# A gated two-layer block, second pass: the attention mask is written into PSUM by VectorE and ScalarE instead of by TensorE

## The edit

`max_pair`'s two banks are filled with the mask by a VectorE copy (`seed_max`) and `exp_pair`'s by a ScalarE copy (`seed_exp`), each from one 128x128 bf16 tile broadcast over 8 heads. The matmuls then all accumulate on what lies there. The transposed mask comes from one transpose more, beside those of the shift, and one ScalarE copy brings both to SBUF, 640 columns instead of 512. The two matmuls that add the shift go behind the scores of their `fill`. Before the pass, four matmuls write the four banks once. VectorE takes the first maximum, the attention normalisation, the mask and U earlier in its step. GpSimd makes the masked copies UM ahead of its other element-wise work; TensorE waits for UM (`m_made`) ahead of fill(0) of the next step, and the input transposes wait for `qk_read` instead. Pass A passes no mask and keeps its order.

```diff
@@ buffers
-        sh_T = [sb(f"sh_T{n}", [P, 4 * P], BF16)[:, :] for n in range(2)]
+        sh_mask_T = [sb(f"sh_T{n}", [P, 5 * P], BF16)[:, :] for n in range(2)]
+        sh_T = [t[:, 0:4 * P] for t in sh_mask_T]
+        mask_T = [t[:, 4 * P:5 * P] for t in sh_mask_T]
@@ GpSimd step_b: the masked copies, moved from the end to here; they give qk_read
+                if live(1):
+                    s = (k + 1) % RING
+                    pool.wait_ge(u_made, 1)
+                    pool.sem_inc(u_made, -1)
+                    pool.sem_inc(qk_read, 1)
+                    mine(nc.gpsimd.tensor_scalar(UM[s][:, :, 0, :], U[s][:, :, :], heads_eo[:, 0:1], 0.0,
+                                                 ALU.mult, ALU.add))
+                    nc.gpsimd.tensor_scalar(UM[s][:, :, 1, :], U[s][:, :, :], heads_eo[:, 1:2], 0.0,
+                                            ALU.mult, ALU.add).then_inc(m_made, 1)
                 if live(0):
                     mine(nc.gpsimd.tensor_tensor(xs(i), xs(i), bo_bc[:, :], ALU.add))
...
@@ ScalarE
+            def seed_exp(ring):
+                nc.scalar.activation(exp_pair[:, :, :, :].rearrange("p i h t -> p (i h) t"),
+                                     mask_T[ring].rearrange("p (o t) -> p o t", o=1).broadcast_to([P, H // 2, P]),
+                                     ACT.Copy).then_inc(exp_seeded, 1)
+            def exp_settled(n):
+                act.wait_ge(scores, 1)
+                act.sem_inc(scores, -1)
+                nc.scalar.activation(a_probs[n], exp_pair[:, :, :, :].rearrange("p i h t -> p (i h) t"), ACT.Exp,
+                                     scale=SCALE).then_inc(act_own, 1)
+            def probs_settled():
+                act.wait_ge(act_own, 1)
+                act.sem_inc(act_own, -1)
+                act.sem_inc(probs_made, 1)
             def step_b(i, k, live):
                 odd = k % 2 == 1
                 if live(-2):
-                    exp_pair_of(1)
+                    exp_settled(1)
                 if live(-1):
                     act.wait_ge(shift_Td, 1)
                     act.sem_inc(shift_Td, -1)
-                    nc.scalar.activation(sh_T[(k + 1) % 2], bank_tb[1][:, 0:4 * P], ACT.Copy).then_inc(shift_out, 1)
+                    nc.scalar.activation(sh_mask_T[(k + 1) % 2], bank_tb[1][:, 0:5 * P], ACT.Copy).then_inc(shift_out, 1)
+                if live(-2):
+                    probs_settled()
+                    seed_exp(k % 2)
...
                 if live(-2):
-                    exp_pair_of(0)
...
+                if live(-1):
+                    if live(-2):
+                        probs_settled()
+                    else:
+                        act.wait_ge(mask_T_made, 1)
+                        act.sem_inc(mask_T_made, -1)
+                    seed_exp((k + 1) % 2)
+                elif live(-2):
+                    probs_settled()
@@ VectorE
+            def seed_max(ring):
+                v.tensor_copy(max_pair[:, :, :, :].rearrange("p i h t -> p (i h) t"),
+                              mask_b[ring].rearrange("p (o t) -> p o t", o=1).broadcast_to([P, H // 2, P]))\
+                 .then_inc(max_seeded, 1)
...
+                if live(0):
+                    n_max = mine(max_pair_of(0, k % 2))
+                    settle(n_max)
+                    seed_max(k % RING)
 # attn_back/reciprocal/attn_normed, the mask and U stand here now, unchanged,
 # ahead of bn_aggr and the absmax reduction (they stood behind them and behind the first maximum)
...
                 if live(0):
-                    max_pair_of(0, k % 2).then_inc(max_read, 1)
...
-                if live(0):
                     n_max = mine(max_pair_of(1, k % 2))
                     settle(n_max)
-                    vec.sem_inc(max_read, 1)
+                if live(1):
+                    seed_max((k + 1) % RING)
+                if live(0):
                     mine(v.tensor_copy(sh_v[:, :, :, 0], a_nmax[:, k % 2, :].rearrange("p (i b) -> p i b", i=4)))
@@ TensorE
-            def fill(n, now, before, ring, mask_now=None, mask_before=None):
-                masked = mask_now is not None or mask_before is not None
+            def fill(n, now, before, ring, seeded=False):
                 lo, hi = 2 * n, 2 * (1 - n)
-                if now is not None and masked:
-                    for b in range(2):
-                        mm(max_pair[:, b, :, :], ident[:, :], mask_now.rearrange("p (o t) -> p o t", o=1)
-                           .broadcast_to([P, HG, P]), start=True, stop=False, skip_group_check=True)
-                if before is not None:
+                def add_shift(start):
                     for r in (hi, hi + 1):
-                        mm(exp_pair[:, r % 2, :, :], ones_b[32 * r:32 * r + 32, :],
-                           sh_T[ring][32 * r:32 * r + 32, :], start=True, stop=False, skip_group_check=True)
+                        last = mm(exp_pair[:, r % 2, :, :], ones_b[32 * r:32 * r + 32, :],
+                                  sh_T[ring][32 * r:32 * r + 32, :], start=start, stop=False, skip_group_check=True)
+                    return last
+                if before is not None and not seeded:
+                    add_shift(True)
                 for c in range(DC):
                     if now is not None:
                         for r in (lo, lo + 1):
                             last = mm(max_pair[:, r % 2, 2 * c:2 * c + 2, :], U[now][32 * r:32 * r + 32, c, :],
                                       UM[now][32 * r:32 * r + 32, DC + c, :, :],
-                                      start=not masked, stop=True, skip_group_check=True)
+                                      start=not seeded, stop=True, skip_group_check=True)
                         if c == DC - 1:
                             last.then_inc(max_scores, 1)
                     if before is not None:
                             last = mm(exp_pair[:, r % 2, 2 * c:2 * c + 2, :], U[before][32 * r:32 * r + 32, DC + c, :],
                                       UM[before][32 * r:32 * r + 32, c, :, :],
                                       start=False, stop=True, skip_group_check=True)
-                        if c == DC - 1 and not masked:
+                        if c == DC - 1 and not seeded:
                             last.then_inc(scores, 1)
-                if before is not None and masked:
-                    for b in range(2):
-                        last = mm(exp_pair[:, b, :, :], mask_before, ident[:, :].rearrange("p (o t) -> p o t", o=1)
-                                  .broadcast_to([P, HG, P]), start=False, stop=True, skip_group_check=True)
-                    last.then_inc(scores, 1)
+                if before is not None and seeded:
+                    add_shift(False).then_inc(scores, 1)
 
             def weigh_pair(k4, n):
                 pe.wait_ge(probs_made, 1)
             pe.drain().then_inc(pass_ends[0], 1)
             pe.wait_ge(pass_ends[0], 5)
 
+            for b in bank_max + bank_exp:
+                last = mm(b, ident[:, :], ident[:, :].rearrange("p (o t) -> p o t", o=1).broadcast_to([P, HG, P]),
+                          start=True, stop=True, skip_group_check=True)
+            last.then_inc(primed, 2)
             def step_b(i, k, live):
                 now = k % RING if live(0) else None
                 before = (k + 2) % RING if live(-2) else None
-                masks = (mask_b[k % RING] if live(0) else None, mask_b[(k + 2) % RING] if live(-2) else None)
-                if live(-1):
-                    pe.wait_ge(max_read, 1)
-                    pe.sem_inc(max_read, -1)
-                fill(0, now, before, k % 2, *masks)
+                if live(0):
+                    pe.wait_ge(max_seeded, 1)
+                    pe.sem_inc(max_seeded, -1)
+                if live(-2):
+                    pe.wait_ge(exp_seeded, 1)
+                    pe.sem_inc(exp_seeded, -1)
+                if live(0):
+                    pe.wait_ge(m_made, 1)
+                    pe.sem_inc(m_made, -1)
+                fill(0, now, before, k % 2, True)
                 if live(-3):
                     attn_transpose()
                 if live(-1):
                     pe.wait_ge(shift_made, 1)
                     pe.sem_inc(shift_made, -1)
                     for b in range(4):
-                        last = nc.tensor.transpose(bank_tb[1][:, b * P:(b + 1) * P], sh[:, b * P:(b + 1) * P],
-                                                   ident[:, :])
-                    last.then_inc(shift_Td, 1)
+                        nc.tensor.transpose(bank_tb[1][:, b * P:(b + 1) * P], sh[:, b * P:(b + 1) * P], ident[:, :])
+                    nc.tensor.transpose(bank_tb[1][:, 4 * P:5 * P], mask_b[(k + 3) % RING], ident[:, :])\
+                      .then_inc(shift_Td, 1)
                 if live(1):
                     pe.wait_ge(in_out, 1)
                     pe.sem_inc(in_out, -1)
```

(58 more changed lines are left out.)

## The computation

```python
x = x + tanh(g_xattn[0]) * attention(layernorm(x), ctx, ctx)                 # pass A
x = x + tanh(g_ffn[0])   * fp8_gemm(layernorm(x))                            # pass A
x = x + tanh(g_xattn[1]) * masked_attention(layernorm(x), ctx, ctx, mask)    # pass B
x = x + tanh(g_ffn[1])   * ternary_ffn(layernorm(x))                         # statistics in B, product in C

def masked_attention(q, k, v, mask):      # mask: 128 x 128 int32 per batch entry
    qh, kh, vh = (split_heads(t @ W.T + b) for t, W, b in ...)
    scores = einsum('bhqd,bhkd->bhqk', qh, kh) / sqrt(16)
    scores = where(mask[:, None] == 0, -1e9, scores)
    return merge_heads(softmax(scores) @ vh) @ Wo.T + bo
```

## The kernel as it stood

| | |
|---|---|
| time, median of three runs | 2465.34 us |
| profiled execution, its own time | 2460.99 us |
| its span, first to last instruction | 2459.2 us |
| granted TensorE clock, mean | 0.978 of full speed |
| busy, share of the span: TensorE matmuls / VectorE / ScalarE / GpSimd | 88% / 66% / 58% / 46% |
| 860 to 1960 us (pass B), busy: TensorE / VectorE / ScalarE / GpSimd | 1041 / 583 / 510 / 423 us of 1100 |

### One profiled run, no edit

One profiled execution on the slowest core, in us unless ns is written; L12 is line 12 of the kernel. 1 busy time (PEld: TensorE's weight loads), 2 busy tenths in 40 slices (PEclk: granted clock), 3 DMA queues, 4 the chain that ended last, 5 costly groups with the idle time before them and its releaser, 6 DMA issues. The chain is left out here.

```text
span 2459.2 us, 74014 instructions
## 1 busy us (share of the span) xinstructions
PE 2168.4 (88%) x25884; PEld 1537.5 (63%) x25884; DVE 1611.5 (66%) x3702; ACT 1430.5 (58%) x2375; POOL 1129.2 (46%) x1905
## 2 busy tenths in 40 slices
PE   3888888888888859999999999999999999999957
PEld 2666666666666547667666766666666666666635
DVE  4888888888888845555555555555554555555569
ACT  1788787887877734444444444544544444544469
POOL 2666666666666633433343343434333433434320
PEclk6999999999999979999999999999999999999989
DMA  2111111111111000000000000000000000000025
GB/s 70 45 40 43 40 41 43 40 41 42 39 43 43 15 21 21 21 18 21 18 21 18 19 20 18 21 18 21 17 21 18 21 18 18 21 18 21 4 85 189
DMA packets 95564, 80.56 MB, mean 33 GB/s; under 512 B 11392, under 2 KB 95360, under 8 KB 95360
## 3 DMA queue, kind: packets, MB, share of 16 engines
q1 hardware_dynamic: 95360, 77.44, 10.4%
HBM read 60.63 MB, written 16.78 MB: 31 GB/s over the span
## 5 line engine op out<-in xcount | busy, mean ns | idle before, releaser
L553 ACT ACTIVATE probs<-bank_exp 128x1024 f32<-128x1024 f32 x512 | 523.8, 1023 | 679.0 <-ACTq L552 679.0
L787 DVE TENSOR_REDUCE a_nmax<-bank_max 128x8 f32<-128x1024 f32 x512 | 625.7, 1222 | 330.9 <-DVEq L786 326.2
L1044 PE MATMUL bank_max<-UM,U 32*128 32x256 f32 x4096 | 588.7, 405 | 4.6 <-PEq L1079 2.5
L1051 PE MATMUL bank_exp<-UM,U 32*128 32x256 f32 x4096 | 531.1, 377 | 0.0
L510 POOL TENSOR_TENSOR ff_y<-ff_y,gamma_bc 128x256 f32<-128x256 f32 x128 | 92.8, 725 | 804.8 <-POOLq L509 804.8
L1068 PE MATMUL bank_o<-probs,V 128*17 128x128 f32 x8192 | 324.2, 275 | 127.4 <-PEq L1064 126.9
L1051 PEld LDWEIGHTS bank_exp<-UM,U 32*128 32x128 f32 x4096 | 391.9, 185 | 0.6
L1068 PEld LDWEIGHTS bank_o<-probs,V 128*17 128x17 f32 x8192 | 187.7, 96 | 275.7 <-issue 275.3
L1044 PEld LDWEIGHTS bank_max<-UM,U 32*128 32x128 f32 x4096 | 354.3, 186 | 8.6 <-issue 7.9
L1165 PE MATMUL bank_t<-spare,wT 128*128 128x128 f32 x2048 | 259.1, 280 | 0.9 <-PEq L1162 0.9
L1165 PEld LDWEIGHTS bank_t<-spare,wT 128*128 128x128 f32 x2048 | 241.3, 194 | 1.6 <-issue 1.6
(11 more groups left out here) (163 smaller groups left out, 4151.6 us busy)
## 6 DMA issues: line engine op xcount, KB each, us to landing
ctx<-in_ctx SPq DMA_DIRECT2D x256, 128.0 KB, 2.1
X<-in_x SPq DMA_DIRECT2D x128, 128.0 KB, 2.1
out_y<-X SPq DMA_DIRECT2D x64, 256.0 KB, 2.1
ff_qq<-in_mask_BxSxS_ik SPq DMA_DIRECT2D x128, 64.0 KB, 1.8
X<-in_L_xattn_Wq SPq DMA_DIRECT2D x1, 256.0 KB, 2.7
X<-in_L_xattn_Wk SPq DMA_DIRECT2D x1, 256.0 KB, 3.1
X<-in_L_xattn_Wv SPq DMA_DIRECT2D x1, 256.0 KB, 3.8
X<-in_L_xattn_Wo SPq DMA_DIRECT2D x1, 256.0 KB, 4.2
```

Of the source, the lines that this page charges most:

```text
L553: nc.scalar.activation(a_probs[n], exp_pair[:, :, :, :].rearrange("p i h t -> p (i h) t"), ACT.Exp, scale=SCALE).then_inc(probs_made, 1)
L787: return v.tensor_reduce(a_nmax[:, k2, n * H // 2:(n + 1) * H // 2], max_pair[:, :, :, :].rearrange("p i h t -> p (i h) t"), axis=AX.X, op ...
L1044: last = mm(max_pair[:, r % 2, 2 * c:2 * c + 2, :], U[now][32 * r:32 * r + 32, c, :], UM[now][32 * r:32 * r + 32, DC + c, :, :], start=not ...
L1051: last = mm(exp_pair[:, r % 2, 2 * c:2 * c + 2, :], U[before][32 * r:32 * r + 32, DC + c, :], UM[before][32 * r:32 * r + 32, c, :, :], sta ...
```

## A guess before measuring

Pass B was taken as TensorE-bound, with VectorE nearly level afterwards: steps of 11.0 us fall to 9.4 us, and 128 times 1.6 us is 205 us, so 2465 - 205 = 2260 us, range 2215 to 2325 us.

## Timing with the edit

The kernel now needs 6.8% less time.

The changed kernel takes 2298.45 us (four runs, 2296.5 to 2301.6) beside 2465.17 us: a ratio of 0.9322, 95% interval 0.9306 to 0.9338, so 167 us less. Its profiled execution has a span of 2294.4 us at a mean granted clock of 0.963.

What follows compares the result with a forecast made beforehand.

Steps and rivals of the forecast that it cites:

- The mask matmuls are worth 1.96 us a step, and TensorE alone then needs 9.15 us: Pass B, TensorE: two fills' mask pairs removed, 1.96 us of an 11.0 us step; TensorE alone then needs about 9.15 us.
- The shift matmuls only change place, one transpose adds 0.1 us: Pass B, TensorE: shift matmuls only move; one added bf16 transpose takes about 0.1 us a step.
- VectorE comes level with TensorE and makes the step 9.4 us: Pass B: with two copies and gaps VectorE needs close to 9.2 us, nearly level with TensorE, at 9.4 us a step.
- A gain of 1.6 us a step: Pass B: each step, taken as 11.0 us before and expected at 9.4 us, gets 1.6 us shorter.
- 128 times that is the gain of the kernel, 205 us: Whole kernel: 128 steps times 1.6 us is 205 us, taken from 2465 us to give 2260 us.
- GpSimd's earlier copies keep UM off the path: Pass B, GpSimd: making the masked copies UM earlier should keep them off the path; no size given.
- The strongest way to a slower kernel: Pass B: reduction, copy and signals in series with both fills, 11.55 us a step, about 2535 us; chance of slower 0.06.

## Afterwards

### Why the prediction was right, and where it missed

The forecast was 2260 us with a range of 2215 to 2325; 2298 us came, 7% less than before. The main cause is the one it named: TensorE bounds the second pass (31.80 of 32.00 us busy in a steady stretch of the changed kernel, too) and no longer does the mask matmuls. With these alone left out of the kernel before, and nothing put in their place, it took 0.937 of its time; with GpSimd's masked copies UM moved first in its step as well, 0.903; the changed kernel takes 0.932. Three words are used below: a step is the work on one batch entry, a fill is the score matmuls of half of the heads (two in a step), and a jump is the loop's return to its start after every eight steps.

Step by step:

- *The mask matmuls are worth 1.96 us a step, and TensorE alone then needs 9.15 us.* Taking them out of the kernel with the masked copies first brought the step from 10.66 to 8.89 us, so 1.77. The forecast took its number from differences of start times around the pairs. The two fills did become 2.05 us shorter, but the projections ahead of them and the transposes behind took 0.27 us more, perhaps as they had overlapped with mask matmuls. TensorE alone needs 9.26 us, not 9.15.
- *The shift matmuls only change place, one transpose adds 0.1 us.* This step missed. The changed kernel's step is 9.26 us, where the kernel without mask matmuls and with the masked copies first had 8.89, so 0.37 more. Of that, 0.11 us in each of two fills is the shift matmuls: behind the scores they no longer run beside the first score matmuls (1.29 us a fill against 1.18). The transpose of the mask is about 0.05, and 0.12 is a later start of the second weighing of V (0.44 us behind the last input transpose against 0.32), perhaps because the exponential is now signalled through a wait of ScalarE for its own result.
- *VectorE comes level with TensorE and makes the step 9.4 us.* This missed too. VectorE is 93% busy (29.70 of 32.00 us, so 8.6 us a step, where the forecast had 8.3 and 0.9 of gaps), but with its and ScalarE's copies left out the steps stayed at 9.26 us to the hundredth. The copies end 0.6 to 1.0 us ahead of the fills that want them, so the part of this step that has each maximum and its copy fit between two fills was right.
- *A gain of 1.6 us a step.* 1.57 was measured, but from other numbers: the step of 11.0 us that the forecast started from is the longer of two kinds (10.66 and 11.00, mean 10.83), and the 9.4 us was as much too long as the start. Two misses offset each other.
- *128 times that is the gain of the kernel, 205 us.* This is where the 38 us went. 127 spacings of 1.57 us are 199 us. Of these, 13 or 14 us went at the loop's 13 jumps (4.5 us each instead of 3.5: the granted clock is 0.50 for about 3.4 us behind every one, before behind 6 of 13), 10 in the first steps, where the pipeline fills (the first eight steps fell from 81.4 to 79.1 us only), 8 between the last steps and the end (149.5 us became 157.9), and 2 ahead of the pass; 165 are left, which is the difference of the two spans. With 16 steps in a round of the loop, so with seven jumps fewer, the changed kernel took 33 us less (0.919). Without the two kinds of copies it took 18 us less, nearly all of it in the filling and emptying of the pipeline.
- *GpSimd's earlier copies keep UM off the path.* Right, but the forecast put no price on it, and it decides the outcome: with them last again, the changed kernel took 2507 us, 1.8% more than before the change at all. TensorE waited about 0.9 and 1.86 us in turn at the input transposes, and behind 34 of the 59 long waits the granted clock fell to 0.50. The same move alone in the kernel before changed the time by 0.2%, inside its interval (0.996 to 1.000). The two parts need each other: shortening TensorE's step by 1.6 us brings its input transposes ahead of the old order's masked copies.
- *The strongest way to a slower kernel: reduction, copy and signals in series with both fills, 2535 us.* It did not come. The slower kernel that does lie close by is another, that of GpSimd's order.

What the runs leave open: what TensorE waits for in the 3 us of a jump. No engine is busy at its end. In the traces a packet of the instruction DMA queue starts right ahead of each of these idle times, before and after the change, and the only free jumps (six of 13 in the kernel before without its mask matmuls, two of 13 with the masked copies moved first as well) are those without such a packet. That speaks for the fetching of TensorE's instructions, but no run changed that by itself. The parts of the 0.37 us are read from differences of start times; none was undone by itself. VectorE's new order was not tried alone.

The masks are added only because matmuls without a start accumulate on what another engine wrote, and four matmuls touch the banks once ahead of the pass. The Trainium skill, "PSUM — Partial Sum Buffer", section "Terms", says that a status bit decides between overwriting and accumulating, and that only TensorE's instructions change it. No run here shows that by a time of its own; the four matmuls stand once ahead of 128 steps.

### What to carry to other kernels

Work that only prepares an accumulator can leave a TensorE-bound loop for engines with room, even where one of them then reads as 93% busy: what counts is whether its result is there before the bank is wanted, and leaving the new work out of one run tells that at once. When the bounding engine's list is shortened, look in the old timeline for every producer that was ready only just in time, and move it in the same change: without that the changed kernel was 1.8% slower than the one before, and that move alone gained nothing that the times show. Take the mean of several steps as the unit of the sum, and count the loop's jumps and the pipeline's ends apart from the steady steps.

### What was not expected of the hardware

- A jump of the loop costs 4.5 us in the changed kernel, of which 2.85 are idle TensorE (2.6 to 3.2) and the rest a halved granted clock (0.50) for about 3.4 us; with eight steps of 9.26 us a round that is 6%. In the kernel before, jumps with 2.2 to 2.7 us of idle time left the clock at 1.00 in 7 of 13 cases.
- In the kernel before with the mask matmuls left out, rounds of eight steps took 78.1 us and 83 to 85 us in turn over most of the pass: six of 13 jumps cost nothing (8 times 9.76 is 78.1). From 1056 to 1139 us, around one of these and through the round behind it, the trace has no packet of the instruction queue; in the next round, to 1223 us, it has nine. Free jumps came only in the two kernels whose TensorE has the fewest matmuls and weight loads in eight steps, 1,696, against 1,712 in the changed kernel and 1,824 before. Whether the length of the loop's body decides it was not tested.
- Waits of 1.85 to 2.0 us at the input transposes, one in every second step, were followed by a granted clock of 0.50 within 1.6 us in 34 of 59 cases; none of the 55 shorter ones (1.0 us or less) between them was.
